# Splitting the first adj tile into two column halves, and a narrower warm-up constant, in a two-layer graph convolution kernel

**Profile.** How to read it: one execution, slowest core, us unless ns; L and a number is a source line. 1 busy time by engine, 2 the same in 40 slices (tenths; PEclk the granted TensorE clock), 3 DMA queues, 4 the chain that set the end, 5 groups by cost and what they waited for, 6 DMA issues and landing times.

```text
span 798.0 us, 10296 instructions
## 1 busy us (share of the span) xinstructions
PE 790.9 (99%) x3591; PEld 658.8 (83%) x3591; DVE 425.1 (53%) x487; ACT 344.4 (43%) x365; POOL 15.4 (2%) x14
## 2 busy tenths in 40 slices
PE   9999999999999999999999999999999999999997
PEld 7888888888888888888888888888888888888886
DVE  6854445445445344444544556545665655556563
ACT  6744444444444344444444344343343434334350
POOL 0000000000000000000000000000000000000000
PEclk9999999999999999999999999999999999999999
DMA  9964655546546455465555648696786868777670
GB/s 334 397 229 164 214 173 171 207 140 227 174 147 231 159 188 175 162 213 174 186 203 197 224 145 276 213 277 226 224 271 175 282 210 276 238 214 263 187 256 32
DMA packets 80161, 168.62 MB, mean 211 GB/s; under 512 B 36240, under 2 KB 37904, under 8 KB 80144
## 3 DMA queue, kind: packets, MB, share of 16 engines
q1 hardware_dynamic: 79568, 167.87, 63.5%
q10 hardware_dynamic: 576, 0.52, 0.2%
HBM read 156.31 MB, written 8.39 MB: 206 GB/s over the span
## 4 chain that ended last, share of the span: by engine, by line
PE 99%; DVE 0%; issue 0%; POOLq 0%; POOL 0%; ACT 0%
PE acc L698 30%; PE acc L699 30%; PE acc L697 30%; PE lin L698 2%; PE lin L697 2%; PE lin L699 2%; PE rows L699 1%; PE rows L698 1%; PE rows L697 1%; PE back L713 0%; PE acc L718 0%; POOLq L59 0%; DVE stats L556 0%; POOL rstd L689 0%; ACT norm L385 0%
## 5 line engine op out<-in xcount | busy, mean ns | idle before, releaser
L465 DVE TENSOR_TENSOR chunk_lo<-raw,chunk_hi 128x1024 fp32r<-128x1024 f32 (+1 forms) x260 | 312.9, 1207 | 298.1 <-ACT chunk_hi L315 296.1
L315 ACT ACTIVATE chunk_hi<-raw 128x1024 fp32r<-128x1024 f32 x252 | 267.8, 1063 | 399.9 <-PE acc L699 363.7
L697 PE MATMUL acc<-chunk_hi,z_hi 128*128 128x512 f32 (+1 forms) x520 | 200.7, 386 | 0.0
L698 PE MATMUL acc<-chunk_lo,z_hi 128*128 128x512 f32 (+1 forms) x520 | 200.6, 386 | 0.0
L699 PE MATMUL acc<-chunk_hi,z_lo 128*128 128x512 f32 (+1 forms) x520 | 200.6, 386 | 0.0
L698 PE MATMUL acc<-chunk_lo,x_hi 128*128 128x512 f32 x510 | 198.5, 389 | 0.0
L697 PE MATMUL acc<-chunk_hi,x_hi 128*128 128x512 f32 x510 | 198.5, 389 | 0.0
L699 PE MATMUL acc<-chunk_hi,x_lo 128*128 128x512 f32 x510 | 198.4, 389 | 0.0
L698 PEld LDWEIGHTS acc<-chunk_lo,z_hi 128*128 128x128 f32 x520 | 97.7, 188 | 19.8
L699 PEld LDWEIGHTS acc<-chunk_hi,z_lo 128*128 128x128 f32 x520 | 97.7, 188 | 19.6
L697 PEld LDWEIGHTS acc<-chunk_hi,z_hi 128*128 128x128 f32 x520 | 97.7, 188 | 19.5
(11 more groups left out here) (75 smaller groups left out, 373.8 us busy)
## 6 DMA issues: line engine op xcount, KB each, us to landing
raw<-adj_t SPq DMA_DIRECT2D x252, 512.0 KB, 3.5
feat_raw<-x_t SPq DMA_DIRECT2D x8, 512.0 KB, 4.3
h_t<-act_t SPq DMA_DIRECT2D x8, 512.0 KB, 3.7
feat_raw<-h_t SPq DMA_DIRECT2D x8, 512.0 KB, 4.7
res_h<-h_t SPq DMA_DIRECT2D x8, 512.0 KB, 4.8
res_x<-x_t SPq DMA_DIRECT2D x8, 512.0 KB, 6.0
row_in<-squares SPq DMA_DIRECT2D x112, 32.0 KB, 3.3
out<-norm SPq DMA_DIRECT2D x14, 256.0 KB, 4.0
```

The costliest lines, as they stand in the source:

```text
L315: nc.scalar.activation(chunk_hi[c % RING][:], raw[c % RING][:], ACT.Copy).then_inc(hi_ready, 1)
L465: return nc.vector.tensor_tensor(out=out_lo, in0=src, in1=hi.bitcast(F32), op=ALU.subtract)
L697: nc.tensor.matmul(dst, sh, mh, start=start, stop=False, skip_group_check=resumed)
L698: nc.tensor.matmul(dst, sh, ml, start=False, stop=False, skip_group_check=resumed)
```

**Starting point.**

| | before |
|---|---|
| time, median of 3 runs | 799.97 us (799.64 to 800.67) |
| profiled execution: time / span | 799.8 us / 798.0 us |
| TensorE matmul busy | 790.9 us (99% of the span) |
| VectorE busy | 425.1 us (53%) |
| ScalarE busy | 344.4 us (43%) |
| HBM read / written | 156.31 MB / 8.39 MB |

**Task.**

```python
def _graph_conv(feats, adj, W, b):
    agg = adj @ feats                                  # (4096,4096) @ (4096,256)
    cat = jnp.concatenate([feats, agg], axis=-1)
    return jax.nn.relu(jnp.einsum('nd,df->nf', cat, W) + b)
h = _graph_conv(x, adj, W1, b1)
out = jax.nn.relu(_graph_conv(h, adj, W2, b2) + h)
x = _layernorm(x + out, axis=-1)                       # all float32
```

**Change tried.** The first k tile of adj (128 x 512) is loaded by two transfers of 256 columns each (rows of adj), each with a semaphore. ScalarE and VectorE split each half by itself, and TensorE multiplies the high and the low parts by halves; the products with x's low part still take the whole tile. The second tile of the first chunk is multiplied operand by operand, too. The warm-up's constant tile has 256 columns in place of 512, and is multiplied 10 times in place of 7. Flags that tell the simulator about accumulation groups go along.

```diff
-    WARM = 7
+    WARM = 10
+    FIRST = BLOCK // 2
...
-            warm = sb("warm", [P, BLOCK], F32R, start)
+            warm = sb("warm", [P, FIRST], F32R, start)
...
             def load_first():
-                for c in range(HEAD):
+                for at, landed in zip((slice(0, FIRST), slice(FIRST, BLOCK)),
+                                      (first_landed, head_landed[0])):
+                    sp.dma_start(raw[0][:, 0, at], adj_t[0, 0, :, 0, at]).then_inc(landed, 16)
+                sp.dma_start(raw[0][:, 1, :], adj_t[0, 0, :, 1, :]).then_inc(raw_landed[0], 16)
+                for c in range(1, HEAD):
                     for j, landed in enumerate((head_landed[c], raw_landed[c])):
                         sp.dma_start(raw[c][:, j, :], adj_t[0, c, :, j, :]).then_inc(landed, 16)
-                        if c:
-                            load_x_tile(sp, c, j)
+                        load_x_tile(sp, c, j)
...
+            def first_high():
+                for at, landed, ready in zip((slice(0, FIRST), slice(FIRST, BLOCK)),
+                                             (first_landed, head_landed[0]),
+                                             (first_hi_ready, head_hi_ready)):
+                    act.wait_ge(landed, 16)
+                    nc.scalar.activation(chunk_hi[0][:, 0, at], raw[0][:, 0, at],
+                                         ACT.Copy).then_inc(ready, 1)
...
+            def first_low():
+                for at, hi, ready in zip((slice(0, FIRST), slice(FIRST, BLOCK)),
+                                         (first_hi_ready, head_hi_ready),
+                                         (first_lo_ready, head_lo_ready)):
+                    dve.wait_ge(hi, 1)
+                    low(chunk_lo[0][:, 0, at], raw[0][:, 0, at],
+                        chunk_hi[0][:, 0, at]).then_inc(ready, 1)
...
             def warm_up():
                 pe.wait_ge(warm_ready, 1)
                 for _ in range(WARM):
-                    nc.tensor.matmul(back[:, 0:2, :], warm[:, 0:P], warm[:], start=True, stop=True)
+                    nc.tensor.matmul(back[:, 0, :], warm[:, 0:P], warm[:], start=True, stop=True)
...
             def aggregate_first():
+                left, right = slice(0, FIRST), slice(FIRST, BLOCK)
+                pe.wait_ge(first_hi_ready, 1)
+                pe.wait_ge(x_first_ready, 1)
+                first_pass(x_hi, chunk_hi[0], at=left, start=True)
                 pe.wait_ge(head_hi_ready, 1)
-                pe.wait_ge(x_first_ready, 1)
-                first_pass(x_hi, chunk_hi[0], start=True)
+                first_pass(x_hi, chunk_hi[0], at=right)
+                pe.wait_ge(first_lo_ready, 1)
+                first_pass(x_hi, chunk_lo[0], at=left)
                 pe.wait_ge(head_lo_ready, 1)
-                first_pass(x_hi, chunk_lo[0])
+                first_pass(x_hi, chunk_lo[0], at=right)
                 pe.wait_ge(x_head_lo_ready, 1)
                 first_pass(x_lo, chunk_hi[0])
-                for c in range(HEAD):
+                pe.wait_ge(hi_ready, 1)
+                pe.wait_ge(x_hi_ready, 1)
+                first_pass(x_hi, chunk_hi[0], j=1)
+                pe.wait_ge(lo_ready, 1)
+                first_pass(x_hi, chunk_lo[0], j=1)
+                pe.wait_ge(x_lo_ready, 1)
+                first_pass(x_lo, chunk_hi[0], j=1).then_inc(chunk_used, 1)
+                for c in range(1, HEAD):
                     for j in range(CK):
-                        if c == 0 and j == 0:
-                            continue
```

More of the change, by code:

```diff
@@ L118, in graph_resnorm_kernel @@
         x_head_landed = [sem(f"x_head_landed{i}") for i in range(HEAD)]
+        first_landed = sem("first_landed")
+        first_hi_ready = sem("first_hi_ready")
+        first_lo_ready = sem("first_lo_ready")
         head_hi_ready = sem("head_hi_ready")
@@ L406, in split_first @@
                     for j in range(CK):
+                        if c == 0 and j == 0:
+                            first_high()
+                            continue
                         head_high(c, j)
-                        if c or j:
-                            x_head_high(c, j)
+                        x_head_high(c, j)
                 for c in range(HEAD, CHUNKS):
@@ L616, in split_first @@
                     for j in range(CK):
-                        head_low(c, j)
+                        if c == 0 and j == 0:
+                            first_low()
+                        else:
+                            head_low(c, j)
                         x_head_low(c, j)
@@ L712, in warm_up, with first_pass @@
                 for _ in range(WARM):
-                    nc.tensor.matmul(back[:, 0:2, :], warm[:, 0:P], warm[:], start=True, stop=True)
-            def first_pass(v, moving, start=False):
+                    nc.tensor.matmul(back[:, 0, :], warm[:, 0:P], warm[:], start=True, stop=True)
+            def first_pass(v, moving, j=0, at=slice(0, BLOCK), start=False):
                 for half in range(HALVES):
-                    nc.tensor.matmul(acc[:, half, :], v[:, 0, half * P:(half + 1) * P],
-                                     moving[:, 0, :], start=start, stop=False)
+                    last = nc.tensor.matmul(acc[:, half, at], v[:, j, half * P:(half + 1) * P],
+                                            moving[:, j, at], start=start, stop=start,
+                                            skip_group_check=not start)
+                return last
             def aggregate_first():
+                left, right = slice(0, FIRST), slice(FIRST, BLOCK)
+                pe.wait_ge(first_hi_ready, 1)
+                pe.wait_ge(x_first_ready, 1)
+                first_pass(x_hi, chunk_hi[0], at=left, start=True)
                 pe.wait_ge(head_hi_ready, 1)
-                pe.wait_ge(x_first_ready, 1)
-                first_pass(x_hi, chunk_hi[0], start=True)
+                first_pass(x_hi, chunk_hi[0], at=right)
+                pe.wait_ge(first_lo_ready, 1)
+                first_pass(x_hi, chunk_lo[0], at=left)
                 pe.wait_ge(head_lo_ready, 1)
-                first_pass(x_hi, chunk_lo[0])
+                first_pass(x_hi, chunk_lo[0], at=right)
                 pe.wait_ge(x_head_lo_ready, 1)
                 first_pass(x_lo, chunk_hi[0])
-                for c in range(HEAD):
+                pe.wait_ge(hi_ready, 1)
[6 more added lines that the diff above has]
+                for c in range(1, HEAD):
                     for j in range(CK):
-                        if c == 0 and j == 0:
-                            continue
                         pe.wait_ge((head_lo_ready, lo_ready)[j], c + 1)
@@ L738, in aggregate_first, with aggregate @@
                             last = product(acc[:, half, :], (x_hi[:, k, g], x_lo[:, k, g]),
-                                           (chunk_hi[c][:, j, :], chunk_lo[c][:, j, :]), False, False)
+                                           (chunk_hi[c][:, j, :], chunk_lo[c][:, j, :]), False, False,
+                                           resumed=True)
                     last.then_inc(chunk_used, 1)
-            def aggregate(layer, b, c):
+            def aggregate(layer, b, c, by_halves=False):
                 v_hi, v_lo = ((x_hi, x_lo), (z_hi, z_lo))[layer]
@@ L752, in aggregate @@
                                        (chunk_hi[c % RING][:, j, :], chunk_lo[c % RING][:, j, :]),
-                                       k == 0, k == KT - 1)
+                                       k == 0, k == KT - 1, resumed=by_halves)
                     if c == CHUNKS - 1 and half == 0:
@@ L851, in _ @@
                 pe.wait_ge(x_lo_ready, c + 1)
-                aggregate(0, 0, c)
+                aggregate(0, 0, c, by_halves=True)
             block_products(0, 1)
```

**Outcome.** Run time stayed within half a per cent, up by 0.14%.

| | before | after |
|---|---|---|
| median (lowest to highest), 14 runs each | 799.88 us (799.47 to 800.67) | 800.77 us (800.11 to 801.74) |
| ratio of the times, 95% interval | | 1.0014 (1.0008 to 1.0021) |
| profiled execution: time / span | 799.8 / 798.0 us | 801.46 / 799.7 us |

The kernel became slower by 0.89 us: small, but the interval excludes no change. The profiled execution of after lies in the slower part of its own spread, so its 1.7 us more of span is more than the median shows.

The account below looks back on a forecast made before the run. TensorE was taken to bound the kernel almost alone. A gain of 0.17 us or about half, and a possible 1.5 us loss from a late clock, were both at or under 0.2%, so 799.8 us, range 798.7 to 801.3 us.

Parts of the forecast that it names:

- 0.09 to 0.17 us of gain in the sum: Kernel start: 0.17 us gained if the rise to the higher level comes forward with the work, about half if it stays.
- TensorE bounds the kernel and is dense once it is fast: Whole kernel: TensorE is 99% of the chain of waits; from 7.3 us on, matmuls follow about 0.22 us apart.
- A pause of some 0.8 us would make the rise late: Ahead of the first product: 3 us more at the lower level lose 1.5 us, 801.4 us; slower by over 0.2%: 0.10.
- The argument for the sum: First tile's products: the clock's rise comes forward with the work, giving 0.17 us, or stays at its place, about half.
- The first product starts 0.17 us earlier: First tile: half a tile is rounded sooner, x becomes the last input, start at about 4.55 us instead of 4.72.
- Halving the columns and doubling the count leaves the sum of the first tile's products unchanged: First tile: six products take 4.72 to 7.31 us, 0.43 us each; by halves their sum stays about unchanged.
- The extra transfer is hidden, and the operands keep up: First tile: extra issue hides behind queued transfers; low left half there near 4.9 us, before both high halves are multiplied.
- What the late transfer costs: First microseconds: a later transfer, or a longer split, costs nothing unless it starves TensorE.

**Why the prediction had the wrong sign.**

The forecast was 799.8 us, no difference, with 0.09 to 0.17 us of gain in the sum; measured was 0.89 us slower (799.88 to 800.77 us, ratio 1.0014, interval 1.0008 to 1.0021). That is within 0.2% and inside the stated range, but the other way.

**The main cause is the pause that the shortened warm-up leaves ahead of the first product, with which TensorE's clock rises later.** With the narrower warm-up alone, and the first tile whole, the kernel took 800.50 us, 0.81 us above before. With the same ten multiplications begun 1.06 us later, so that no pause was left behind them, it took 799.86 us, 0.18 us above before, which cannot be told from nothing. The clock's level shows in the spacing of the matmuls: 512 columns every 0.43 us at the lower level, every 0.23 us at the higher. Counted from the first warm-up matmul, the closer spacing was there after 7.1 to 9.1 us in the three profiled kernels with an idle stretch of 0.6 to 1.2 us ahead of the first product (the change, the narrower warm-up alone, and the change with one transfer for the first tile), and after 4.3 to 5.8 us in the five without. The Trainium skill (TensorE: Matmul & The Clock Gate, "What's actually happening") says that the gate goes by how busy TensorE has been recently, and that the rise comes at another moment from one start to the next. The traces agree with the first (7.1 to 9.1 us with the idle stretch, 4.3 to 5.8 us without); for the second there is only the spread of one kernel's runs (1.6 us after, 1.2 us before), as no kernel was profiled twice.

What the start costs can be read at one point. In each of the seven other profiled executions the span differs from that of the kernel before by as much as the start of the second chunk does, to within 0.1 us (from 0.04 us with the split alone to 1.65 us with the change).

Point by point:

- *TensorE bounds the kernel and is dense once it is fast.* Right: the profiled difference of 1.7 us in span has arisen by the second chunk's start (10.34 against 8.69 us), and nothing later adds to it or takes from it.
- *A pause of some 0.8 us would make the rise late, 3 us at the lower level losing half, 1.5 us, and 801.4 us in all: named as the strongest way to the other side, but put at nothing in the sum that gave 799.8 us.* This is the step that failed: the pause came (0.64 us), and its cost belonged in the sum. The narrower warm-up alone cost 0.81 us, about as much as the whole change. The mechanism was right. The size was right only in the one execution profiled, where the closer spacing came 3.03 us later (10.34 against 7.31 us), the second tile's six products took 1.18 us more and the span was 1.7 us longer; the median shows 0.89 us. No row stood behind the 3 us, so that this one agrees is partly luck: with the narrower warm-up alone the closer spacing came 1 us later in the profile (8.27 us), with one transfer 1.9 us later (9.24 us). That the rise is not equally late in every execution would explain the smaller median, but it is not shown, with one profile of each kernel. The argument for the sum, that the rise comes forward with the work or stays at its place, had no row behind it either: the trace before held one example of a rise, and that one followed a warm-up that ran on to the first product (to 4.83 us as recorded, against a start at 4.72).
- *The first product starts 0.17 us earlier.* Right in direction, larger in size: 4.34 against 4.72 us, 0.38 us, as the x tile also landed earlier. With the split and the old warm-up it was 0.10 us (4.62 us).
- *Halving the columns and doubling the count leaves the sum of the first tile's products unchanged.* Right where the operands are there: with the change and one transfer for the first tile they took 2.69 us (4.93 to 7.62 us), against 2.59 us before.
- *The extra transfer is hidden, and the operands keep up.* Wrong. The right half's rounding could start only at 5.02 us, after 0.87 us of waiting for the transfer, where the whole tile had been rounded from 4.03 us on. TensorE stood still between the halves (0.38 us by the records), and the first tile's products took 4.34 to 7.78 us, 3.44 us in place of 2.59. The second tile was rounded from 5.89 us on, where it had been from 4.93. The left half's low part was ready at 4.61 us (4.18 plus 0.43), but the program multiplies the right half's high part ahead of it; another order was not tried.
- *What the late transfer costs.* Little on the median: with the split alone and the old warm-up the kernel took 799.95 us, 0.26 us above before with an interval that includes zero. But it takes away what an early clock could give: there the clock was high by 5.72 us, and TensorE then waited 0.25 us for the second chunk, which it began at 8.73 us, no earlier than the 8.69 us of the kernel before. The two costs do not add: in the profile of the change, where the clock is late, TensorE no longer waits for the second chunk.

So the split did not pay even with a warm-up that leaves no pause: with 14 multiplications of 256 columns the kernel took 799.93 us, 0.24 us above before and not distinguishable from it.

**What to carry to other kernels.**

In this kernel ten warm-up multiplications cost 0.81 us when they ended 1 us ahead of the first product, and nothing that can be told from noise when they ran on to it. So judge a warm-up by whether it reaches the first real operand, not by its count alone: look for idle time between its last matmul and the first product, and read the level of the clock from the spacing of equal matmuls on either side. When the work in front of an engine is brought forward, check that whatever filled the time before it still reaches it. Cutting the first transfer in two brought its first half forward here (rounded from 3.73 us in place of 4.03), but the second tile, behind it in the queue, came later (5.89 in place of 4.93 us).

**What the runs showed of the hardware.**

At the start of the program a transfer's place in the queue counted more than its size. ScalarE rounded SyncE's second adj transfer, after waiting for it, from 4.93 to 5.27 us in the four traces where it was a tile of 256 KB (from 4.93 us in the kernel before), and from 4.90 to 5.02 us in the four where it was half a tile of 128 KB (from 5.02 us in the change). Equal transfers differ by up to 0.3 us between executions: the first whole tile was rounded from 4.03 to 4.30 us, the first half from 3.69 to 3.73 us. The third adj transfer, 256 KB in both, landed 4.1 us after its issue in the kernel before and 4.2 us in the change; but in the kernel before it is the first tile of the second chunk, and in the change the second tile of the first. The row of the kernel before:

```profile
4.93 0.63 ACT L331 ACTIVATE chunk_hi<-raw 128x512 fp32r<-128x512 f32 x1 [0.27 <-DMA raw<-adj_t]
```

The DMA view of the first 4 us, before and then after, shows more packets and fewer bytes in the same time; a half tile has as many rows as a whole one (128, of 1 KB in place of 2 KB):

```profile
DMA packets 405, 0.61 MB, mean 152 GB/s; under 512 B 32, under 2 KB 184, under 8 KB 405
```

```profile
DMA packets 529, 0.51 MB, mean 127 GB/s; under 512 B 51, under 2 KB 510, under 8 KB 529
```

Whether the count of packets is what delays the queue was not tested by a run of its own.
